# Block sums by pairs one unit later, C21 and C22 in one add, and LayerNorm pieces placed unit by unit in an eight-core transformer layer

**Trace summary.** One profiled execution on the slowest core, in us unless ns is written; L12 is line 12 of the kernel. 1 busy time (PEld: TensorE's weight loads), 2 busy tenths in 40 slices (PEclk: granted clock), 3 DMA queues, 4 the chain that ended last, 5 costly groups with the idle time before them and its releaser, 6 DMA issues.

```text
span 6038.3 us, 78472 instructions; the slowest of 8 cores (6012.2 to 6038.3 us)
## 1 busy us (share of the span) xinstructions
PE 4762.3 (79%) x21380; PEld 2095.8 (35%) x21380; DVE 3688.1 (61%) x6918; ACT 2486.9 (41%) x4000; POOL 1525.3 (25%) x948
## 2 busy tenths in 40 slices
PE   4557777678786787968879788887879878797979
PEld 2223333233332333423434333333334333343434
DVE  5576675676756666566565655756566565656555
ACT  3244432344433444334444445344443444434433
POOL 1342223332133321242112411134111331114102
PEclk8778888889898898989989899998989889898989
DMA  6345355364363652554425443344423453254434
GB/s 132 90 88 100 83 88 134 91 168 116 73 163 105 193 142 82 169 155 158 142 74 182 152 137 101 110 166 153 144 77 129 151 178 127 73 179 150 142 110 143
DMA packets 259894, 777.47 MB, mean 129 GB/s; under 512 B 24848, under 2 KB 76048, under 8 KB 259216
## 3 DMA queue, kind: packets, MB, share of 16 engines
q1 hardware_dynamic: 141200, 475.15, 23.9%
q0 software_dynamic: 118272, 297.31, 20.3%
HBM read 747.71 MB, written 110.62 MB: 142 GB/s over the span
## 4 chain that ended last, share of the span: by engine, by line
PE 51%; DVE 26%; issue 9%; ACT 7%; DMA 4%; POOL 1%; DVEq 1%; ACTq 0%; SPq 0%; POOLq 0%
PE pb L688 50%; ACT FM L858 3%; DVE BN L986 2%; DVE BN L987 2%; DVE H L1008 2%; DVE pb L1074 1%; DVE FM L1165 1%; DVE RING L1142 1%; DVE FM L1007 1%; DVE FM L1163 1%; DVE FM L1008 1%; DVE H L1007 1%; DMA RING<-w_fd 1%; DVE PSB L1034 1%; PE TP L638 1%
## 5 line engine op out<-in xcount | busy, mean ns | idle before, releaser
L688 PE MATMUL pb<-FM,RING 128*128 128x512 bf16 x10496 | 2477.8, 395 | 572.5 <-DVE pb L1074 356.1
L688 PEld LDWEIGHTS pb<-FM,RING 128*128 128x128 bf16 x10496 | 1046.5, 101 | 1947.9 <-issue 833.3
L688 PE MATMUL pb<-RING,H 128*128 128x512 bf16 x6272 | 1489.0, 395 | 278.5 <-ACT pb L774 102.3
L494 POOL TENSOR_TENSOR X<-X,PSB 128x1024 f32<-128x1024 f32 x224 | 526.1, 2351 | 2177.7 <-DVE X L1055 1036.4
L774 ACT ACTIVATE pb<-pb 128x512 f32<-128x512 f32 x704 | 412.7, 586 | 1525.5 <-PE pb L688 1468.2
L688 PEld LDWEIGHTS pb<-RING,H 128*128 128x128 bf16 x6272 | 625.7, 101 | 1093.8 <-issue 428.7
L783 ACT ACTIVATE pb<-pb 128x512 f32<-128x512 f32 x704 | 409.7, 582 | 1007.1 <-PE pb L688 1005.5
L1074 DVE TENSOR_TENSOR pb<-pb,PSB 128x512 f32<-128x512 f32 x448 | 313.1, 699 | 576.2 <-ACT PSB L795 548.8
L688 PE MATMUL pb<-H,RING 128*128 128x512 bf16 x1792 | 474.5, 427 | 143.1 <-DVE pb L1074 78.5
L1056 DVE TENSOR_TENSOR X<-X,pb 128x512 f32<-128x512 f32 x512 | 346.9, 686 | 355.0 <-PE pb L688 344.6
L1055 DVE SCALAR_TENSOR_TENSOR X<-pb,X 128x512 f32<-128x512 f32 x384 | 263.1, 690 | 347.0 <-PE pb L688 339.7
(11 more groups left out here) (112 smaller groups left out, 4414.3 us busy)
## 6 DMA issues: line engine op xcount, KB each, us to landing
RING<-s_pk SPq DMA_DIRECT2D x652, 512.0 KB, 4.4
RING<-s_pk SPq DMA_DIRECT2D x316, 384.0 KB, 4.2
s_pk<-RING POOLq DMA_DIRECT2D x108, 512.0 KB, 7.0
XS<-x_in POOLq DMA_DIRECT2D x36, 1024.0 KB, 8.0
y_out<-X POOLq DMA_DIRECT2D x32, 1024.0 KB, 5.1
X<-x_in POOLq DMA_DIRECT2D x28, 1024.0 KB, 8.7
H<-x_in POOLq DMA_DIRECT2D x24, 1024.0 KB, 12.9
s_pk<-RING POOLq DMA_DIRECT2D x52, 384.0 KB, 7.8
```

The source lines that it names most:

```text
L494: gp.tensor_tensor(dst, dst, ps(q)[:, None, :].broadcast_to([P, 2, 512]), ALU.add).then_inc(g_add, 1)
L688: ins = t.matmul(dst[:, :], lhs, rhs, start=(fresh and k == 0), stop=True, skip_group_check=True)
```

**Starting point.**

- time, median of 3 runs: 6056.56 us (6037.77 to 6497.18)
- profiled execution: time, and span of its slowest core: 6039.85 us, 6038.3 us
- spans of the 8 cores: 6012.2 to 6038.3 us
- granted TensorE clock, mean of each core: 0.896 to 0.901
- TensorE busy in 500 us from 1000 us on, and from 3500 us on: 368.97 us, 427.88 us
- granted clock in those stretches: 0.88, 0.92
- chain that ended last, by engine: PE 51%, DVE 26%, issue 9%, ACT 7%, DMA 4%, POOL 1%

**Task.**

```python
def _layernorm(x, w, b):
    mu = mean(x); var = mean((x - mu) ** 2)
    return (x - mu) * rsqrt(var + 1e-5) * w + b

def mixer(x):                                   # x is layernorm(input), (32, 2048, 1024) float32
    xn = _layernorm(x, norm1_w, norm1_b)
    gate, gate_gate = split(xn @ gate_w + gate_b)       # units ga, gg
    u = xn * silu(gate) @ state_w + state_b             # units u
    Bm = silu(gate_gate) @ state_w + state_b            # units b
    delta = softplus(mean(xn @ state_w + state_b))
    y = scan(h -> exp(-delta) * h + delta * Bm * u)     # along the sequence
    x = x + y @ out_w + out_b                           # units o
    x2 = _layernorm(x, norm2_w, norm2_b)
    return x + gelu(x2 @ mlp_w1 + mlp_b1) @ mlp_w2 + mlp_b2   # units m1, m2 (4096 wide)

def ffn(x):                                     # weights int32, times 1/127
    return (silu(x @ wg.T) * (x @ wu.T)) @ wd.T         # units fg, fu, fd (3072 wide)

x = x + mixer(layernorm(x))
x = x + ffn(layernorm(x))
```

**Patch.**

- The sums of the input blocks (unit_sums) become pair_sums: four operations on 1024 columns for two units, one loop later than before for ga, gg and m1. The sums of LayerNorm pieces also go by pairs.
- C22 and C21 are made in one VectorE operation (hi) of 1024 columns over two adjoining PSUM banks, after p4 and p5. The upper blocks of fg are evicted in one ScalarE operation, and those of fu gated in one VectorE operation.
- For m2 and the first two chunks of fd, the row add of p7 goes from ScalarE (copy to PSB) and GpSimd to VectorE (row7). GpSimd keeps it for o and the last chunk of fd.
- The copy to PSB of ga and fg goes from VectorE to ScalarE.
- The bias rows (c_ob, c_mb) are added by accumulating DMAs, not by GpSimd; the residual add goes from GpSimd to VectorE.
- Each part of a LayerNorm piece has a unit of its own (stats and apply by halves, ln1's eviction in four parts); ROW is double-buffered; ln3's evictions and half of most of ln2's go from ScalarE to VectorE.
- Scans are spread over the fu units of the first two chunks, and the delta chain runs during ga and the end of m2.
- Weights are stored over groups 0 and 1, not 0 to 2, so that each is loaded ready-made from group 2 on at the latest. Preparation runs one unit later, and the order of the u and b units differs.

```diff
...
-PS_DVE = ("ga", "m1", "fg")
+GATED = ("b", "fu")
+PS_POOL = ("o", "fd2")
+ROW7 = ("m2", "fd")
+PS_DVE = ("m1",)
+PS_ACT = ("ga", "gg", "u", "fg", "b", "fu", "o", "fd2")
...
-STORE_GROUP = {("o", 0): 0, ("m2", 0): 0, ("m2", 1): 1, ("m2", 2): 2, ("m2", 3): 2,
-               ("fd", 0): 1, ("fd", 1): 0, ("fd", 2): 2}
+STORE_GROUP = {("o", 0): 0, ("m2", 0): 0, ("m2", 1): 1, ("m2", 2): 0, ("m2", 3): 1,
+               ("fd", 0): 0, ("fd", 1): 1, ("fd", 2): 0}
...
-        for i in (0, 2):
-            out += [("u", g, 0, i), ("u", g, 0, i + 1), ("b", g, 0, i), ("b", g, 0, i + 1)]
-        return out
+        return out + [(k, g, 0, i) for k, i in (("u", 0), ("u", 1), ("u", 2), ("b", 0), ("b", 1),
+                                                ("u", 3), ("b", 2), ("b", 3))]
...
-    return STORE_GROUP[pkg] if pkg[0] in TOK else pkg[1] % 3
+    return STORE_GROUP[pkg] if pkg[0] in TOK else pkg[1] % 2
...
+                m, b, o = q[("m1", g, 0, 0)], q[("gg", g + 1, 0, 0)], q[("o", g + 1, 0, 0)]
                 for i in range(4):
-                    self.place(("ln1", g + 1, i), [m + 8 + 4 * i + d for d in range(5)])
-                b = self.q[("gg", g + 1, 0, 0)]
-                for i, at in enumerate(((-2, -1, 0, 1, 2), (2, 3, 4, 5, 6), (4, 5, 6, 7, 8), (6, 7, 8, 9, 10))):
-                    self.place(("ln3", g, i), [b + d for d in at])
-                w = self.q[("o", g + 1, 0, 0)]
-                for i in range(4):
-                    self.place(("ln2", g + 1, i), [w + i, w + i + 1, w + i + 2, w + i + 2, w + i + 3])
-            else:
-                last = self.q[("m2", g, 3, 3)]
-                for i in range(4):
-                    self.place(("ln3", g, i), [last] * 5)
-        last = self.q[("o", 0, 0, 3)]
-        for i in range(4):
-            self.place(("ln2", 0, i), [last] * 5)
+                    ln, u = ("ln1", g + 1, i), m + 6 * i
+                    self.put("stats", ln, u, u + 1)
+                    self.put("apply", ln, u + 2, u + 3)
+                    self.put("turn", ln, u + 3)
+                    self.put("evict", ln, u + 4, u + 5, u + 6, u + 7)
+                self.put("sums", ("ln1", g + 1, 1), m + 15)
+                self.put("sums", ("ln1", g + 1, 3), m + 26)
+                for i, (st, ap, ev) in enumerate(((-2, 0, 2), (0, 2, 4), (1, 4, 6), (2, 6, 9))):
+                    ln = ("ln3", g, i)
+                    self.put("stats", ln, b + st, b + st)
+                    self.put("apply", ln, b + ap, b + ap + 1)
+                    self.put("turn", ln, b + ap + 1)
+                    self.put("evict", ln, b + ev)
+                self.put("sums", ("ln3", g, 1), b + 7)
+                self.put("sums", ("ln3", g, 3), b + 10)
+                for i, a in enumerate((2, 4, 5, 6)):
+                    ln = ("ln2", g + 1, i)
+                    self.put("stats", ln, o + i + 1, o + i + 1)
+                    self.put("late", ln, o + a, o + a)
+                    self.put("turnmid", ln, o + a + 1)
+                    self.put("lateev", ln, *([o + 3, o + 3, o + 4, o + 4] if i == 0 else [o + a + 1] * 2))
+                    if i > 0:
+                        self.put("evict", ln, o + a + 1)
+                self.put("sums", ("ln2", g + 1, 1), o + 5)
+                self.put("sums", ("ln2", g + 1, 3), o + 7)
...
+        PB = E(nc.psum_tensor("PB", [P, 3072], F32))
         TP = E(nc.psum_tensor("TP", [P, 1024], F32))
-        TPB = TP[:, :].bitcast(BF16).rearrange("p (h k f) -> p h k f", h=2, k=8)
-        B1 = [bank[0], bank[3]]
-        B2 = [bank[1], bank[4]]
-        B3 = [bank[2], bank[5]]
+        TPB = TP[:, :].bitcast(BF16).rearrange("p (q h k f) -> p q h k f", q=2, h=2, k=4)
+        B1 = [PB[:, 0:512], PB[:, 1536:2048]]
+        B3 = [PB[:, 512:1024], PB[:, 2048:2560]]
+        B2 = [PB[:, 1024:1536], PB[:, 2560:3072]]
+        B32 = [PB[:, 512:1536], PB[:, 2048:3072]]
+        B13 = [PB[:, n:n + 1024].rearrange("p (b f) -> p b f", b=2) for n in (0, 1536)]
...
+        def wait_b1(en, q):
+
+            k = kind[q]
+            if k in GATED:
+                en.wait_ge(v_hif, plan.count(GATED, q))
+            elif k == "fg":
+                en.wait_ge(a_hi, plan.count(("fg",), q))
+            elif k in NLB:
+                en.wait_ge(a_c21, plan.count(NLB, q))
+            elif k in ROW7:
+                en.wait_ge(v_r7, plan.count(ROW7, q))
+            else:
+                wait_ps(en, q)
...
             def add_mb(g, i):
-                gp.wait_ge(d_mb, 16 * g + 16)
-                gp.wait_ge(a_row, plan.ln_n[("ln2", g, i)] + 1)
-                gp.tensor_tensor(as_pair(ZP[i]), as_pair(ZP[i]),
-                                 OBM[:, None, :].broadcast_to([P, 2, 1024]), ALU.add).then_inc(g_mb, 1)
+                gp.wait_ge(v_xadd, 4 * g + i + 1)
+                gp.dma_start(out=as_pair(X[:, i * 2048:(i + 1) * 2048]),
+                             in_=c_mb[:, None, :].broadcast_to([P, 2, D]),
+                             accum_op=ALU.add).then_inc(d_mb[i], 16)
...
-                t.wait_ge(v_c22, q + 1)
+                t.wait_ge(v_hi, q + 1)
...
                 if joined:
                     p7(q - 1)
                     p4(q - 1)
+                    for ln, part in plan.todo("turnmid", q):
+                        turn(ln)
...
+                if kind[q] == "fg":
+                    ac.activation(sl_hi(out_buf(u), u[3]), B13[q % 2], f, **kw).then_inc(a_hi, 1)
+                else:
+                    ac.activation(sl(out_buf(u), 2, u[3]), B1[q % 2], f, **kw).then_inc(a_c21, 1)
...
+            def pair_sums(buf, i, signal):
+
+                sums(lambda pos: sl2(buf, pos, i - 1), sl2(buf, 2, i - 1), sl2(buf, 2, i - 1), signal)
...
+            def row7(q):
+                if kind[q] not in ROW7:
+                    return
+                u = units[q]
+                dv.wait_ge(p_prod["p7"], q + 1)
+                d = dst_half(u, 1).rearrange("p (b f) -> p b f", b=2)
+                row_add(u, d, B1[q % 2][:, None, :].broadcast_to([P, 2, 512])).then_inc(v_r7, 1)
+                dv.wait_ge(v_r7, plan.count(ROW7, q))
...
-            def c22(q):
+            def hi(q):
                 u = units[q]
-                b1, b2 = B1[q % 2][:, :], B2[q % 2][:, :]
+                k = kind[q]
                 dv.wait_ge(p_prod["p5"], q + 1)
-                if u[0] in PAK:
-                    row_add(u, b2, 1, 1).then_inc(v_c22, 1)
+                dv.wait_ge(p_prod["p4"], q + 1)
+                if k in TOK:
+                    row_add(u, dst_half(u, 1), B32[q % 2]).then_inc(v_hi, 1)
                     return
                 wait_ps(dv, q)
-                dv.tensor_tensor(b1, b2, ps(q), ALU.add).then_inc(v_c22, 1)
-                if u[0] in BFK:
-                    dv.wait_ge(v_c22, q + 1)
-                    if u[0] == "fu":
-                        dv.wait_ge(a_c22, plan.count(NLK, q - 1))
-                    gated(u, b1, 3).then_inc(v_c22f, 1)
-
-            def c21(q):
-                u = units[q]
-                b3 = B3[q % 2][:, :]
-                dv.wait_ge(p_prod["p4"], q + 1)
-                if u[0] in PAK:
-                    row_add(u, b3, 1, 0).then_inc(v_c21, 1)
-                    return
-                wait_ps(dv, q)
-                ins = dv.tensor_tensor(b3, b3, ps(q), ALU.add)
-                if u[0] in BFK:
-                    seq(ins)
-                    if u[0] == "fu":
-                        dv.wait_ge(a_c21, plan.count(NLK, q - 1))
-                    ins = gated(u, b3, 2)
-                ins.then_inc(v_c21, 1)
+                dv.tensor_tensor(B13[q % 2], B32[q % 2].rearrange("p (b f) -> p b f", b=2),
+                                 ps(q)[:, None, :].broadcast_to([P, 2, 512]), ALU.add).then_inc(v_hi, 1)
+                if k == "fu":
+                    dv.wait_ge(v_hi, q + 1)
+                    dv.wait_ge(a_hi, plan.count(("fg",), q - 1))
+                    d = sl_hi(out_buf(u), u[3])
+                    dv.tensor_tensor(d, d, B13[q % 2], ALU.mult).then_inc(v_hif, 1)
+                if k == "b":
+                    dv.wait_ge(v_hi, q + 1)
+                    gated(u, B1[q % 2], 2)
+                    gated(u, B3[q % 2], 3).then_inc(v_hif, 1)
...
+            def add_x(g, i):
+                if g > 0:
+                    dv.wait_ge(d_xr[i], 16 * g)
+                else:
+                    dv.wait_ge(d_x0[i], 16)
+                dv.wait_ge(g_add, plan.count(PS_POOL, plan.q[("o", g, 0, i)]))
+                dv.wait_ge(a_row, 2 * plan.ln_n[("ln2", g, i)] + 2)
+                for h in range(2):
+                    ins = dv.tensor_tensor(xt(i, h), xt(i, h), zt(i, h), ALU.add)
+                ins.then_inc(v_xadd, 1)
...
+                        if k == "fu" and i % 2 == 1:
+                            dv.wait_ge(v_fin, plan.count(DVK, n))
+                            pair_sums(H[c % 2], i, s_set["h"])
...
+                        if k == "ga" and i % 2 == 1:
```

(163 more changed lines are left out.)

564 lines of the change are left out of this document (266 added, 298 removed).

**Outcome.** Change in run time: -8.2%.

The changed kernel takes 0.918 of the time before, 95% interval 0.904 to 0.932; its profiled execution has a span of 5532.1 us where the kernel before had 6038.3. Two of the three timed runs of the change were disturbed on one die or both, the granted clock of their cores down to 0.83 (median 5848.84 us, fastest 5533.92), so from here on undisturbed runs, or the cores of an undisturbed die, are compared.

A forecast was written before the change was run, and what follows sets the result against it. TensorE bounds the time, idle mostly behind late VectorE and ScalarE work: 1276 us idle less 570 plus 100 gives about 800, and with 4593 us busy about 5400 us; range 5150 to 5700 us for 8 in 10.

The forecast's parts named there:

- The direction and the size: Whole kernel: 5400 us, 5150 to 5700 for 8 in 10; faster by over 2% 0.87, slower by over 2% 0.06.
- The reason given: VectorE (busy 61%) and ScalarE (41%): in-order queues late, not full; nearly all of TensorE's other 1276 us waits on them.
- The four large waits: TensorE's waits for C22 add, ScalarE's seed, set sums and LayerNorm row: 945 us, of which 60%, 570 us, goes.
- New waits: Fused add starts only after the fourth product and holds the third back: 100 us added.
- the chain: Between fourth and third product: row add and fused add, 2.5 us, have three products, 2.8 us, at 0.236 us a matmul.
- thinner slack: Strongest opposite case: small VectorE lateness stalls, 1.5 us in each of 704 units, 1056 us, time 6200 us; slower 0.06.
- TensorE's own time: TensorE, waiting less, is granted about 0.93 instead of 0.897, so its busy time goes from 4762 to 4593 us.
- idle time than forecast: TensorE's idle time becomes about 800 us, from 1276 us.
- a main brake: VectorE's sums sit behind 313.7 us of waiting for ScalarE's last activation of the same unit; the change takes them out.
- VectorE's load: VectorE's work stays about even: some 350 us saved, some 400 us added by row add, residual add and LayerNorm evictions.

**Why the prediction was right in the whole and off in its terms.**

**The direction and the size.** Forecast were 5400 us, 5150 to 5700, faster; the changed kernel took 5533.92 us (profiled span 5532.1), 0.918 of the time before. The reason given was that VectorE and ScalarE, queues that work in order, were late and not full, and that moving their work would free TensorE. VectorE is busy 62% now and was 61%, and TensorE's idle time fell from 1276 to 880 us: that reason stands.

**The four large waits.** The forecast took 60%, 570 us, off the 945 us that TensorE waited for the C22 add, ScalarE's seed, the sums of a set and a LayerNorm row. They fell by 583 us (434.5 to 276.6, 216.2 to 25.0, 184.0 to 4.7, 110.1 to 55.4). The 60% had no row behind it, and that the sum came out so near is luck: the seed and the sums lost nearly all of their waits, the C22 add little more than a third.

**New waits, the term that was mis-sized.** Set at 100 us, they came to 184: the row adds of o, m2 and fd rose from 174 to 308 us, the LayerNorm evictions now on VectorE added 40, the weight preparation 11. The forecast had the chain right (row add and fused add, 2.5 us, against three products, 2.8 us) but with products at 0.236 us a matmul, the mean at a granted clock of 0.897. At full clock, as in the u and b stage after the change, 224 matmuls and 36 transposes (0.89 us for 16) take 50.04 us, so a matmul takes 0.214 us and three products 2.6 us, and the two operations with their gaps took 2.84 us (3612.49 to 3615.33 us of the trace): in the faster kernel the slack was gone in the row units. With only this row add of m2 and fd put back on ScalarE and GpSimd the row adds held TensorE for 188 us and the kernel took 5415.00 us, 119 less than with the whole change. That one move is a loss inside the gain. The way in which the forecast feared to be wrong, thinner slack that costs 1.5 us in each of 704 units, is what happened, but in the row units alone, and for 134 us and not 1056.

**TensorE's own time.** The granted clock rose as forecast, 0.897 to 0.933 on the slowest core, but its busy time fell to 4651.7 us, not to 4593. The forecast scaled busy time by the mean clock of the whole span, which counts idle time too. Over TensorE's busy time alone (the granted clock of each moment, weighted by busy time) it was 0.927 before and 0.954 after, and 4762.3 x 0.927 / 0.954 = 4628 us; the other 24 us stay open. With 80 us more idle time than forecast that is the 139 us between the sum, 5393, and 5532.

**The main cause of the gain.** TensorE stands less behind late work on VectorE and ScalarE: its idle time fell by 396 of the 506 us between the two spans, and the rest is its busy time at a higher granted clock. Of the moves that were undone, the largest is the side work taken out of the u and b units: scans, the delta chain and the third LayerNorm. That stage fell from 681 to 402 us over the eight groups, and in the group shown TensorE is busy there without a gap. With half of the scans, the delta chain and the third LayerNorm put back, and the rest of the change kept, the stage took 629 us again and the kernel 5685.80 us, 152 more; ga and m2, which no longer carried the delta chain, took 77 us less. No single part makes the whole: the first LayerNorm in lumps cost 93 us, the sums in the loop of their own unit 94, GpSimd's long operations 85, three store groups 61, the second LayerNorm about 15. All of these but the second LayerNorm, put back at once together with the row add, cost 218 us of the 504. How the other 286 divide among the pairing, the fused operations, the second LayerNorm and smaller moves is not shown.

**What the forecast gave too much weight.** It read the 313.7 us that VectorE's sums waited for ScalarE's last activation as a main brake. With the sums put back behind that activation, 166.4 us of this waiting returned, and 94 us of time. The 184.0 us that TensorE waited for sums had another cause as well, which follows.

**What it did not see.** The fast sums of two SBUF operands stood still beside GpSimd's long adds. In the kernel before, VectorE near the end of a group (start us, us, engine line operation):

```profile
4110.34 0.69 DVE L1055 SCALAR_TENSOR_TENSOR X<-pb,X 128x512 f32<-128x512 f32 x1 [0.95 <-PE pb L688]
4110.95 1.75 DVE L1007 TENSOR_TENSOR FM<-FM 128x512 bf16<-128x512 bf16 x1
4112.81 0.42 DVE L1008 TENSOR_TENSOR FM<-FM 128x512 bf16<-128x512 bf16 x1
...
4120.12 4.26 DVE L1007 TENSOR_TENSOR FM<-FM 128x512 bf16<-128x512 bf16 x1
4124.49 5.83 DVE L1008 TENSOR_TENSOR FM<-FM 128x512 bf16<-128x512 bf16 x1
4130.25 0.41 DVE L1009 TENSOR_TENSOR FM<-FM 128x512 bf16<-128x512 bf16 x1
```

and GpSimd in the same time:

```profile
4107.91 4.51 POOL L506 TENSOR_TENSOR H<-H 128x2048 f32<-128x2048 f32 x1
...
4119.61 4.49 POOL L506 TENSOR_TENSOR H<-H 128x2048 f32<-128x2048 f32 x1
...
4125.53 4.50 POOL L536 TENSOR_TENSOR X<-X,H 128x2048 f32<-128x2048 f32 x1
```

and TensorE, which waited for the last of these sums (in brackets its idle time before):

```profile
4131.56 1.87 PE L688 MATMUL pb<-FM,RING 128*128 128x512 bf16 x4 [11.28 <-DVE FM L1010]
```

Sums that take 0.42 us ended 0.3 us after GpSimd's adds did (4112.42, 4124.10, 4130.03 us); the row add at 4110.34, which reads PSUM, kept its 0.69 us beside one. The longest reached 15.02 us, over four GpSimd adds and the DMA issues between them, and TensorE stood for 16.62 us:

```profile
1949.28 15.02 DVE L1007 TENSOR_TENSOR FM<-FM 128x512 bf16<-128x512 bf16 x1
```

```profile
1948.99 2.35 POOL L494 TENSOR_TENSOR X<-X,PSB 128x1024 f32<-128x1024 f32 x1
1951.29 4.50 POOL L506 TENSOR_TENSOR H<-H 128x2048 f32<-128x2048 f32 x1
...
1957.20 2.36 POOL L494 TENSOR_TENSOR X<-X,PSB 128x1024 f32<-128x1024 f32 x1
1959.50 4.50 POOL L506 TENSOR_TENSOR H<-H 128x2048 f32<-128x2048 f32 x1
```

```profile
1966.05 1.87 PE L688 MATMUL pb<-FM,RING 128*128 128x512 bf16 x4 [16.62 <-DVE FM L1010]
```

In the whole trace of before, all 70 sums and differences of two SBUF operands (TENSOR_TENSOR) that began during a GpSimd add or multiplication of more than 2 us, and not in its last 0.3 us, were lengthened; of 529 VectorE operations reading PSUM that began during one, none took over 2% more than usual. Counting each VectorE operation against the fastest tenth of its line and shape, those more than 15% over it lost some 340 us before the change and some 25 us after it, all but 5 us of that beside GpSimd operations. Of the 184.0 us that TensorE waited for the last sum of a set, 117 us are such lost time, and of all its waits 208 us. VectorE's load is told by it too: it was forecast about even, 50 us more, and fell by 269 us, so that without the lost time it rose by some 47 us. Put back, GpSimd's long operations brought some 190 us of it and 85 us of time. The Trainium skill, "SBUF — State Buffer", section "SBUF: two separate sides", says that the two engines share a port pair which one instruction holds to its end, and that a VectorE operation with two SBUF inputs contends for it with a GpSimd operation that reads SBUF. By that rule, the trace agrees: 5.83 us beside a GpSimd add of 4.50 us for the sum, 0.69 us beside one of 4.51 us for the operation with one PSUM input. The 15.02 us are longer than any one GpSimd instruction; why that sum got no turn between the adds the trace does not show.

**What stays open.** With all the parts above but the second LayerNorm put back at once the kernel took 5752.11 us, 286 less than before: 142 of it in fd, 74 in fg and fu, 62 in u and b. In fd it is the last chunk, 25 us a group (62.1 us before, 36.9 after). It stayed short with GpSimd's adds alone put back (36.9), with the second LayerNorm alone put back (39.9), and with all but that LayerNorm put back (36.6). So neither part alone made it long. The trace of before suggests the two together: in the group above, this chunk ends with the 11.28 us of waiting for the lengthened sums, a wait that came with the old second LayerNorm (m1 started only when its sums were done, not when they were transposed), and holds 14.5 us of waiting for ScalarE's seed. A kernel with both put back was not run, nor one with the single sums and the split C21 and C22.

**What to carry to other kernels.**

Look for the stage that is long for its matmuls (88 us for eight units where 50 would do) and ask what else runs on the engines that feed it; moving that work to stages with slack was worth 152 us here. Before moving work onto an engine that is 60% busy, lay the chain of its unit against the products it must hide behind, at the full clock that the faster kernel will have. When a queue is late, compare its operations with others of the same line and shape before looking for what they wait for: here some 340 us were single operations that took far longer than their like. Try parts alone: a change that gains 504 us can hold one that loses 119.

**What the runs showed of the hardware that was not expected.**

A VectorE sum of two SBUF operands that takes 0.42 us took 5.83 us beside GpSimd adds of 4.5 us, and once 15.02 us over four GpSimd adds, where an operation on PSUM kept its 0.69 us. The granted clock of the u and b stage went with its gaps, 0.84 with 26 us of TensorE idle in 88 and 1.00 without a gap; but the share of idle time does not settle it, since the same stage with its side work put back had 0.91 with 23 us idle in 80, and the last chunk of fd with the second LayerNorm put back had 1.00 with 12 us idle in 40.
